# Message-passing hops of a graph network: one-hots of the targets on ScalarE, picked rows copied out of PSUM, adjacency one-hots by scalar comparison

### What does this kernel compute?

```python
f = feat0
for _ in range(HOP):                       # HOP = 5, H = 8 heads of 16
    msg = f[src] * a[:, :, None]
    agg = jax.ops.segment_sum(msg, dst, num_segments=n)
    f = (1.0 - ALPHA) * agg + ALPHA * feat0
```

### Which lines change?

ScalarE makes the target one-hots of hops 2 to 5, as Relu(1 - |target - column|), one group an iteration ahead of its use, and copies each row block that TensorE picked from PSUM to SBUF; VectorE then weighs that block with the others of group 3. VectorE makes the one-hots of the adjacency factors by `tensor_scalar` against a column, at other places of the order. Before each hop, the four first stagings and both loads of `picks` stand ahead of the split of the table. Cut to its core:

```diff
+            def make_spots(s, r, k):
+                for j in range(G):
+                    ins = nc.scalar.activation(hot[:, k, j, :], iota_bn, ACT.Abs, scale=-1.0,
+                                               bias=dloc[:, bass.ds(r * PER_ITER + (k * G + j), 1)])
+                ins.then_inc(gaps_ready, 1)
+                act.wait_ge(gaps_ready, r * SLOTS + ((s - 1) * GROUPS + k + 1))
+                flat = hot[:, k].rearrange("p g f -> p (g f)")
+                nc.scalar.activation(flat, flat, ACT.Relu, scale=-1.0, bias=ones[:, 0:1]).then_inc(spots_ready, 1)
+
+            def copy_rows(s, r, t):
+                act.wait_ge(rows_gathered, r * ON_PE + (picked_before(s) * ON_PE + t + 1))
+                nc.scalar.copy(ga[:, SLOTS - 1, G - ON_PE + t], bank(7, F)).then_inc(rows_copied, 1)
+
+            def first_groups(s):
+                for k in range(SLOTS):
+                    act.wait_ge(groups_done, s * GROUPS + (k + 1))
+                    stage_group(0, k)
+                for t in range(ON_PE):
+                    load_picks(0, t)
...
             def stage_pass(s):
+                for r0, r1 in cut(0, ITERS - 1, ITERS):
+                    with act.Fori(r0, r1) as r:
+                        for k in range(SLOTS):
+                            if r1 < ITERS:
+                                act.wait_ge(groups_done, r * SLOTS + (SLOTS + s * GROUPS + k + 1))
+                                stage_group(r + 1, k)
+                                if k % 2 == 0:
+                                    load_picks(r + 1, k // 2)
+                            if k == 1:
+                                copy_rows(s, r, 1)
+                            if r1 < ITERS:
+                                make_spots(s, r + 1, k)
+                                if k == SLOTS - 1:
+                                    copy_rows(s, r + 1, 0)
...
-                split_table(s - 1)
                 for t in range(ON_PE):
                     act.wait_ge(picks_out[t], 16 * (ITERS + 1))
+                first_groups(s)
+                split_table(s - 1)
+                for k in range(1, SLOTS):
+                    make_spots(s, 0, k)
+                copy_rows(s, 0, 0)
                 stage_pass(s)
...
             def build_factors(s, r, u):
-                i = win_item(s, r, u)
-                v.tensor_tensor(hot_p[:, u], win_p[:, bass.ds(i, BG)].unsqueeze(2).to_broadcast([P, BG, P]),
-                                iota_p[:].unsqueeze(1).to_broadcast([P, BG, P]), ALU.is_equal)
                 for j in range(BG):
                     i = win_item(s, r, u, j)
+                    v.tensor_scalar(hot_p[:, u, j, :], iota_p[:], win_p[:, bass.ds(i, 1)], None, ALU.is_equal)
                     ins = v.tensor_scalar(prod[:, u, j, :], iota_bn, win_b[:, bass.ds(i, 1)], win_w[:, bass.ds(i, 1)],
                                           ALU.is_equal, ALU.mult)
...
                         if k < SLOTS - 1:
                             dve.wait_ge(got[k], got_at(s, r, k, r0))
-                            weigh(r, k).then_inc(msgs_ready, 1)
                         else:
-                            weigh(r, k, G - ON_PE).then_inc(msgs_ready, 1)
-                        more = k < SLOTS - 1 or r1 < ITERS
-                        r_, k_ = (r, k + 1) if k < SLOTS - 1 else (r + 1, 0)
-                        if more:
-                            dve.wait_ge(groups_done, r * SLOTS + (s * GROUPS + k + 2))
-                            dve.wait_ge(got_first[k_], led_at(s, r_))
-                            onehots(hot, r, k, 1).then_inc(msgs_ready, 1)
-                        if k % 2 == 0:
-                            weigh_gathered(s, r, k // 2)
-                        if r0 < BUILD_ITERS and k % 2:
-                            build_sums(s, r, k // 2)
-                        elif r0 < BUILD_ITERS:
-                            if k == 0:
-                                dve.wait_ge(got_second[k_], led_at(s, r_))
-                            build_factors(s, r, k // 2)
+                            dve.wait_ge(rows_copied, r * ON_PE + (picked_before(s) * ON_PE + ON_PE))
+                        weigh(r, k)
+                        if r0 < BUILD_ITERS:
+                            if k % 2:
+                                build_sums(s, r, k // 2)
+                            if k < BSLOTS:
+                                build_factors(s, r, k)
```

More of the change, by code:

```diff
@@ L332, in gnn_stack @@
         rows_gathered = sem("rows_gathered")
-        rows_used = sem("rows_used")
+        rows_copied = sem("rows_copied")
+        gaps_ready = sem("gaps_ready")
+        spots_ready = sem("spots_ready")
         win_counted = sem("win_counted")
@@ L478, in msgs_before, with msgs_of @@
         def msgs_before(s):
-            return GROUPS + 1 + 2 * s * GROUPS
+            return GROUPS + 1 + (GROUPS + s * GROUPS if s else 0)
+        def msgs_of(s):
+            return 1 if s else 2
         def item_of(r, k, ahead=0):
@@ L800, in stage_group, with load_picks @@
                 nc.scalar.copy(stage[:, to, :], src_it[:, bass.ds(item_of(r, k, ahead), G)]).then_inc(staged, 1)
-            def stage_pass(s):
[L804 to L807, removed]
-                        if k % 2 == 0:
[L809 to L812, removed]
+            def load_picks(r, t):
+                act.dma_start(picks[:, t].rearrange("p b e -> p (b e)"),
+                              picks_d[bass.ds(r, 1), t].rearrange("o p n -> (o p) n")).then_inc(picks_in[t], 16)
@@ L819, in split_table @@
                     nc.scalar.copy(split_of(b0, b1)[0:BN, :, 0, :], na[0:BN, b0:b1]).then_inc(high_ready, 1)
+                make_spots(n + 1, 0, 0)
                 for k in range(BANKS):
@@ L978, in gather_rows @@
                 else:
-                    pe.wait_ge(rows_used, r * ON_PE + (picked_before(s) * ON_PE + t))
+                    pe.wait_ge(rows_copied, r * ON_PE + (picked_before(s) * ON_PE + t))
                 pe.wait_ge(picks_in[t], r * 16 + 16 * (picked_before(s) + 1))
@@ L999, in sum_groups @@
                             pe.wait_ge(prod_ready, r * BSLOTS + (steps_before(s) + u + 1))
-                            pe.wait_ge(rows_used, r * ON_PE + (picked_before(s) * ON_PE + u + 1))
+                            pe.wait_ge(rows_copied, r * ON_PE + (picked_before(s) * ON_PE + u + 1))
                             for j in range(BG):
@@ L1006, in sum_groups @@
                         buckets = buckets_of(pe, item_of(r, k))
-                        pe.wait_ge(msgs_ready, r * (2 * SLOTS) + (msgs_before(s) + 2 * (k + 1)))
+                        m = msgs_of(s)
+                        if s:
+                            pe.wait_ge(spots_ready, r * SLOTS + ((s - 1) * GROUPS + k + 1))
+                        pe.wait_ge(msgs_ready, r * (m * SLOTS) + (msgs_before(s) + m * (k + 1)))
                         for j, b in enumerate(buckets):
@@ L1279, in message_pass @@
                 else:
-                    onehots(hot, 0, 0).then_inc(msgs_ready, 1)
-                    for r0, r1 in cut(0, BUILD_ITERS, ITERS - 1, ITERS):
+                    for r0, r1 in cut(0, BUILD_ITERS, ITERS):
                         message_groups(s, r0, r1)
@@ L1313, in build_sums, with weigh @@
                 dve.wait_ge(acc_ready, r * BSLOTS + (steps_before(s) + u + 2))
[L1315 to L1328, removed]
+            def weigh(r, k):
+                rows_ = ga[:, k].rearrange("p g (h d) -> p (g h) d", h=HEADS)
+                by = ex_it[:, bass.ds(item_of(r, k), G), :].rearrange("p g h -> p (g h)").unsqueeze(2).to_broadcast(
+                    [P, G * HEADS, HD])
+                v.tensor_tensor(rows_, rows_, by, ALU.mult).then_inc(msgs_ready, 1)
             def first_hop():
```

### What does the profiler show before the change?

How to read it: one execution, slowest core, us unless ns; L and a number is a source line. 1 busy time by engine, 2 the same in 40 slices (tenths; PEclk the granted TensorE clock), 3 DMA queues, 4 the chain that set the end, 5 groups by cost and what they waited for, 6 DMA issues and landing times.

```text
span 6545.2 us, 154656 instructions
## 1 busy us (share of the span) xinstructions
PE 4635.4 (71%) x50468; PEld 4302.2 (66%) x50469; DVE 3791.8 (58%) x7589; ACT 437.3 (7%) x1465; POOL 4048.6 (62%) x3707
## 2 busy tenths in 40 slices
PE   3644554451779999996777776777776777776899
PEld 1444443441658888886777776776776677775899
DVE  7776765878885555535555545555544555554211
ACT  0111111111000000000000000000000000001000
POOL 1577776751007777777777776777776777773000
PEclk9655555555999999999999999999999999998999
DMA  3466677650655555544554544455444545553576
GB/s 75 140 196 207 210 211 191 204 180 32 174 167 157 159 159 156 157 142 149 158 157 155 158 151 146 155 158 157 155 155 143 157 154 159 156 156 118 219 271 230
DMA packets 604031, 1069.15 MB, mean 163 GB/s; under 512 B 119906, under 2 KB 428587, under 8 KB 593484
## 3 DMA queue, kind: packets, MB, share of 16 engines
q1 hardware_dynamic: 402952, 424.56, 19.9%
q0 software_dynamic: 131232, 296.59, 16.2%
q10 hardware_dynamic: 69796, 347.36, 16.0%
HBM read 824.70 MB, written 244.61 MB: 163 GB/s over the span
## 4 chain that ended last, share of the span: by engine, by line
PE 41%; DVE 20%; issue 16%; POOL 11%; DMA 7%; DVEq 4%; ACT 1%; POOLq 0%; ACTq 0%; SPq 0%; PEldq 0%; PEld 0%
PE ps L983 24%; POOL U L738 11%; DVE gap L1305 8%; PE ps L1228 6%; PE ps L1003 6%; DVE gap L1294 4%; DMA U<-tab_he,stage 3%; DMA U<-edge_fe 2%; PE ps L1014 2%; DVEq L1294 1%; DVEq L1305 1%; DVE gap L1290 1%; DVE U L1320 1%; DMA U<-tab_f,stage 1%; DVE U L1717 1%
## 5 line engine op out<-in xcount | busy, mean ns | idle before, releaser
L738 POOL DMA_INDIRECT U<-tab_f,stage x2856 | 3085.3, 1080 | 1234.7 <-issue 799.1
L983 PE MATMUL ps<-U,picks 125*128 125x128 bf16 x19584 | 1190.0, 222 | 408.3 <-DVE gap L1305 365.2
L983 PEld LDWEIGHTS ps<-U,picks 125*128 125x128 bf16 x19584 | 1124.3, 99 | 479.2 <-DVE gap L1305 220.1
L1014 PE MATMUL ps<-U 128*125 128x128 f32 x8160 | 1267.6, 288 | 146.9 <-DVE U L1320 144.6
L738 POOL DMA_INDIRECT U<-tab_he,stage x806 | 909.9, 1129 | 447.5 <-issue 234.0
L1014 PEld LDWEIGHTS ps<-U 128*125 128x125 f32 x8160 | 1037.6, 190 | 194.5 <-issue 194.2
L1320 DVE TENSOR_TENSOR U<-U,ex_it 128x512 f32<-128x512 f32 x1020 | 656.5, 644 | 492.9 <-DMA U<-tab_f,stage 391.5
L1272 DVE TENSOR_TENSOR U<-dloc,iota_p 128x500 f32<-128x500 f32 x1225 | 835.1, 682 | 143.8 <-DMA U<-tab_f,stage 98.7
L1116 PE MATMUL ps<-U 125*128 x1632 | 422.4, 440 | 566.6 <-ACT U L870 566.6
L1116 PEld LDWEIGHTS ps<-U 125*128 125x128 f32 x1632 | 363.3, 328 | 626.2 <-issue 626.2
L983 PE MATMUL ps<-split_high,picks 125*128 125x128 bf16 x11016 | 682.4, 219 | 0.0
(11 more groups left out here) (261 smaller groups left out, 3370.0 us busy)
## 6 DMA issues: line engine op xcount, KB each, us to landing
picks<-picks_d ACTq DMA_DIRECT2D x408, 800.0 KB
adj<-gap SPq DMA_DIRECT2D x1408, 64.0 KB
picks_d<-picks SPq DMA_DIRECT2D x102, 800.0 KB, 4.6
edge_fe<-U SPq DMA_DIRECT2D x204, 256.0 KB, 2.8
U<-edge_fe SPq DMA_DIRECT2D x204, 256.0 KB, 2.9
ex_it<-adj SPq DMA_DIRECT2D x30, 1600.0 KB, 6.1
U<-adj SPq DMA_DIRECT2D x30, 1600.0 KB, 6.1
U<-tab_f,stage POOLq DMA_INDIRECT x2856
```

The costliest lines, as they stand in the source:

```text
L738: pool.indirect_dma_start(to[:, k, j, :], None, table, bass.IndirectOffsetOnAxis(ap=stage[:, k, j:j + 1], axis=0)).then_inc(landed[k], 16)
L983: mm = nc.tensor.matmul(bank(7, F), picks[0:BN, t, b, :], split_of(b, b + 1)[0:BN, 0, n, :], start=(b == 0 and n == 0), stop=(b == NB - 1 ...
L1014: mm = nc.tensor.matmul(ps[0:BN, bass.ds(b * F, F)], hot[:, k, j, :], ga[:, k, j, :], start=False, stop=False, skip_group_check=True)
```

### How long did it take before?

| what | value |
| --- | --- |
| median of 3 runs | 6540.36 us (6533.94 to 6544.62) |
| profiled execution | 6547.02 us, span 6545.2 us |
| PE busy | 4635.4 us (71%) |
| PE weight loads (PEld) | 4302.2 us (66%) |
| DVE busy | 3791.8 us (58%) |
| ACT busy | 437.3 us (7%) |
| POOL busy | 4048.6 us (62%) |
| granted clock of TensorE, mean | 0.874 |

### What did the forecast say?

Before, the TensorE-VectorE chain (19.7 us per building iteration) ran abreast of GpSimd (19.5); after, GpSimd limits at about 17.9. Savings of 4 x 65 = 260 us, less 10 for imperfect overlap, gave 6,290 us, range 6,210 to 6,430.

### Faster or slower?

Change in run time: -5.1%.

| what | before | after |
| --- | --- | --- |
| median | 6540.1 us | 6203.44 us (6196.38 to 6208.23, 4 runs) |
| ratio to before, 95% interval | | 0.9485 [0.9469, 0.9501] |
| span of the profiled execution | 6545.2 us | 6201.8 us |
| DVE busy | 3791.8 us (58%) | 3345.0 us (54%) |
| ACT busy | 437.3 us (7%) | 2075.5 us (33%) |

The kernel is 337 us faster, a little beyond the fast end of the range, 6,210 us. From the first VectorE addition that closes hop 1 to the last that closes hop 5, the trace before has 4033.8 us (1934.1 to 5967.9) and the trace after 3700.8 us (1925.4 to 5626.2): 333 us of the gain lie in the four hops 2 to 5: 55 us in hop 2, and 100, 89 and 89 us in hops 3 to 5.

What follows compares the result with a forecast made beforehand.

Steps and rivals of the forecast that it cites:

- the price of the fetching before the change: GpSimd's fetching in one hop before the change: 714 fetches at 1.36 us, from the page's row of L738, 971 us.
- The prediction's own 1.39 us per fetch: GpSimd before the change, building iterations of hops 2 to 5: 780 us for 561 fetches, 19.5 us per 14.
- GpSimd takes 17.9 us in all 51 iterations after the change: GpSimd becomes the limit in each hop: about 17.9 us per iteration, 913 us of fetching, 58 us saved per hop.
- The 0.4 to 0.6 us of stretches per iteration: GpSimd after the change: estimated addition per iteration to 14 x 1.24 = 17.4 us of fetches.
- making the factors ahead shrinks the half iteration to 8.8 us: TensorE and VectorE chain, building iterations: half falls from 9.86 us to 4.37 + 1.1 + 3.3, iteration to 17.6 us.
- VectorE's wide two-operand operations stretch GpSimd's issues: GpSimd's fetches: 2.2 us instead of 1.24 where one begins under a VectorE operation with two SBUF operands.
- an imperfect overlap: The two nearly equal loops, GpSimd's and the chain's: 10 us of the 260 us saving given back.
- The changes of hops: Between hops: earlier stagings cut GpSimd's 20 us of idle time by some 7 us each.
- That ScalarE would be too slow: Strongest rival: Abs and Relu work makes ScalarE slower than the chain, about 6,700 us; slower had chance 0.05.
- That the sixteen narrow comparisons of the factors would stretch GpSimd as the wide ones did: Weaker rival, on GpSimd's fetches: scalar comparisons stretch them, leaving about 6,440 us; no chance of its own given.

### Why the gain came out larger than forecast, and where it came from

**The main cause.** The kernel before was held by a closed chain of TensorE and VectorE in its 176 building iterations (44 in each of four hops): rows fetched by 75 matmuls, weighed, adjacency factors made, products, running sums, next fetch, 9.86 us per half iteration. In the stretch from 4300 to 4340 us that chain has no wait for GpSimd's rows in it. The change makes the factors ahead of the fetch. With the factors alone put back into the chain, and all else of the change kept, the kernel took 6641.2 us, slower than before: a half iteration took 10.1 us, and GpSimd, whose issues were hardly stretched, waited 532 us for the chain. With the factors alone taken out of the chain of the kernel before, the kernel took 6322.8 us: 224 of the 337 us.

GpSimd was no faster than the chain before the change: it never waited within a hop, and 14 of its fetches took the same 19.7 us, of which 2.2 us were stretches. Both loops had to become shorter for the gain. Moving the factors did both, for it also took 218 us of stretches off GpSimd's issues. No run shortens the chain and keeps the stretches, so how much the chain is worth by itself stays open. That it holds the kernel when it is long is shown. In the changed kernel a half iteration of the chain takes 8.3 us in hops 3 to 5, and GpSimd's issuing of 14 fetches per iteration, 17.5 to 17.6 us, is the limit there. In hop 2 it takes 9.2 us, and the chain is still the limit at 18.4 us.

**The step that failed is the price of the fetching before the change.** The prediction took a hop's fetching before as 714 x 1.36 = 971 us. That price counts the gap behind a fetch only where the page calls it an issue gap. GpSimd's waits in the kernel before, 2000 to 6000 us (us in total, times, longest us):

```profile
POOL U L738 <- issue: 789.4, 2587, 0.9
POOL U L738 <- ACT stage L800: 126.8, 231, 20.1
```

The gap is 789.4 / 2587 = 0.305 us. Of the 231 waits put down to a staging, three are the changes of hops, 57.3 us together, and the other 228 are 0.305 us each: the same gap under another name. A fetch cost 1.080 + 0.305 = 1.385 us, and a hop's fetching 989 us; from the first fetch of a hop to the end of its last the trace has 985, 992, 987 and 991 us. For the time after the change the prediction counted whole gaps, so it set a full count against a partial one and lost 18 us per hop, 72 us in all. The prediction's own 1.39 us per fetch, from the stretch of 3900 to 4700 us, was the right price. With it the same sum gives about 6,218 us.

**The step "GpSimd takes 17.9 us in all 51 iterations after the change" came out in its sum, by luck.** It makes 913 us per hop, and the trace has 935, 900, 901 and 904 us, a mean of 910 us or 17.8 us per iteration. But hop 2 takes 18.3 us per iteration, for its chain is longer, and hops 3 to 5 take 17.7 us. The 0.4 to 0.6 us of stretches per iteration were 0.9 us in the building iterations of hop 2 and 0.12 us in those of hops 3 to 5, 0.34 us over all.

**The step "making the factors ahead shrinks the half iteration to 8.8 us" was right for hops 3 to 5**, and a little shy: the half that waits for no fetched rows takes 8.30 us. The products begin before the last of the group's matmuls in front of them has ended in the trace, and they start 5.13 us after the fetch starts, where 4.37 + 1.10 = 5.47 us was counted. For hop 2 it failed: one more matmul with each item's sums makes the half 9.2 us.

**The step "VectorE's wide two-operand operations stretch GpSimd's issues" was right in kind.** With the target one-hots wide on VectorE again, the issues took 93 us more and the kernel 95 us (6298.6 us); with one wide comparison per factor set, 21 and 29 us (6232.7 us). With the same target one-hots by four narrow comparisons, which keep VectorE busier, they took 30 us more and the kernel 28 us (6231.1 us), a third of the wide form's cost.

What a wide operation costs depends on when it runs. In hops 2 to 5 of the kernel before, 994 of 2856 issues began under a wide operation (one was running 0.05 us after their start), with a mean of 1.33 us. With only the factors moved, VectorE ran the same 1984 wide operations in the iterations, and 800 issues began under one, with a mean of 1.14 us. In the changed kernel, with 816 such operations, it was 232 issues and 1.19 us. All other issues took 0.95 us on average in the three kernels.

**The account of the miss.** 250 us were forecast and 337 measured. Of the 87 us, 84 are the fetching: 72 by the price before, and 12 as a hop's fetching after took 910 us and not 913. 10 were given back for an imperfect overlap that didn't show, and about 4 lie outside hops 2 to 5. The changes of hops gave some 17 us where 28 were counted, 11 the other way.

**The changes of hops.** The early stagings were credited with about 7 us each. GpSimd's three pauses between hops 2 and 5 went from 20.1, 19.4 and 17.8 us to 14.4, 13.1 and 15.0 us, about 5 us each. With the stagings back behind the split the pauses were 24.8, 19.8 and 20.4 us and the kernel took 6217.8 us, 14 us more, a difference that the intervals don't keep apart from nothing.

**The rivals.** That ScalarE would be too slow came to nothing: its four Abs and one Relu per group take 1.27 + 0.71 us, in all it is busy 33% of the span, and from hop 2 to hop 5 it loads one function table, 1.3 us at the end of hop 2. That the sixteen narrow comparisons of the factors would stretch GpSimd as the wide ones did came to nothing either: in the changed kernel the 515 issues that began under one had a mean of 0.963 us, about 10 us more in all than undisturbed ones.

The Trainium skill, "SBUF — State Buffer", section "Who interferes with whom", says that a VectorE instruction with two SBUF inputs contends with a GpSimd instruction that reads SBUF. This case's trace agrees: in the kernel before, a fetch that began under such an operation took 1.91 us and not 0.94, and those under running sums, with one operand in PSUM, kept 0.94 us.

What stays open: the gain of the copy of the picked rows by ScalarE, which no run isolates. The parts don't add up to the whole: put back one at a time, the wide target one-hots, the wide factor comparison and the late stagings cost 95, 29 and 14 us, 138 us together, where 113 us are left beside the moved factors.

### What carries over to other kernels?

Where two loops run abreast at nearly the same length, find out for each stage which one is closed: a chain with no wait for the other loop in it holds the time however short the other becomes. A busy engine beside it may fill the same time with stretched instructions, as GpSimd does before the change, and in hop 2 after it. Take work out of that chain (here by making operands one half iteration ahead, in the same engine), and count the next loop with its stretches judged by when the disturbing operations will run and not only by how many there are. Where a saving is the difference of two loop times, count both in the same way: here the gaps that one view named after another releaser were missing on one side, and they were the largest part of the miss.

### What did the runs show of the hardware that was not expected?

An indirect DMA's issue on GpSimd is sensitive at its beginning, and hardly over the rest of its length. In the changed kernel a wide VectorE operation that ran from 0.31 to 1.00 us after the start left it at 0.95 us. In hops 2 to 5 of the kernel before, 696 issues into which a wide operation came only after 0.05 us had a mean of 0.946 us, at most 1.06 us. An issue that began under such operations took up to 1.92 us. One of them, begun at 4312.45 us, lasted 1.91 us, until 4314.36 us, 0.81 us after VectorE's wide operations ended at 4313.55 us; an undisturbed fetch ends 0.94 us after its start. So nearly the whole issue came after the operations. Of 862 issues that began under a wide operation with at least 0.15 us to run, 634 ended 0.80 to 0.83 us after the last of the adjoining wide operations. 213 of the others ended 0.22 to 0.24 us after it, as if they had got in ahead of the last operation; that reading is not shown by a run.

Where the chain of TensorE and VectorE holds the kernel, GpSimd's issues stretched to the same length and GpSimd didn't wait: in hops 3 and 5 of the kernel before, 14 fetches took 19.68 to 19.70 us in iterations 4 to 43. With the wide one-hots off VectorE and the chain at 10.1 us, it waited instead (532 us).
